# A transformer layer on eight cores: rounding, PSUM additions and a spill store reordered in the feed-forward part

### What is the reference?

```python
def _quantize(w):
    gamma = jnp.mean(jnp.abs(w))
    return jnp.clip(jnp.round(w / (gamma + EPS)), -1.0, 1.0)
def _bitlinear(x, w):
    return jnp.matmul(x, _quantize(w).T)

x = x + attn(_layernorm(x), ...)        # x: (8, 2048, 2048), 16 heads, causal
z = _layernorm(x)
x1, x2 = _bitlinear(z, w1), _bitlinear(z, w2)      # w1, w2: (5632, 2048)
x = x + _bitlinear(jax.nn.sigmoid(x1) * x2, w3)    # w3: (2048, 5632)
```

### What does the change do?

Three edits. POOL's queue waits for eight rounds (all quarters of units 0 and 1) before the stores of `x_t1`, and so before everything behind them. ScalarE does all four rounds ahead of `v5copy`. VectorE does `c22` and `u3` directly behind the fourth clip and its drain, and `bsum13` behind them.

```diff
         @blk.gpsimd
         def _(e):
+            e.wait_ge(s_rnd, 8)
             for i in range(2):
                 e.dma_start(xt1_hbm.ap()[i, :, :],
                             BBh[:, (4 + 4 * i) * 2048:(8 + 4 * i) * 2048]
@@ -1356,11 +1357,9 @@
                     if u % 2 == 1:
                         sigmoid(p, u - 1, 2)
                         sigmoid(p, u - 1, 3)
-                    rnd(J)
-                    rnd(J + 1)
-                    rnd(J + 2)
+                    for k in range(4):
+                        rnd(J + k)
                     v5copy(p, u)
-                    rnd(J + 3)
                     if u % 2 == 0:
                         sigmoid(p, u, 0)
                         sigmoid(p, u, 1)
@@ -1512,11 +1511,10 @@
                     u4(p, u)
                     clip(J + 3)
                     e.drain()
-                    if nxt:
-                        bsum13(u + 1)
                     c22(p, u)
                     u3(u)
                     if nxt:
+                        bsum13(u + 1)
                         e.drain()
                         bsum2(u + 1)
                     if u % 2 == 1:
```

### What did one profiled run look like?

One profiled execution on the slowest core, in us unless ns is written; L12 is line 12 of the kernel. 1 busy time (PEld: TensorE's weight loads), 2 busy tenths in 40 slices (PEclk: granted clock), 3 DMA queues, 4 the chain that ended last, 5 costly groups with the idle time before them and its releaser, 6 DMA issues.

```text
span 3247.9 us, 47450 instructions; the slowest of 8 cores (3236.1 to 3247.9 us)
## 1 busy us (share of the span) xinstructions
PE 2787.1 (86%) x15810; PEld 1341.6 (41%) x15810; DVE 1749.3 (54%) x2840; ACT 1549.4 (48%) x2082; POOL 310.4 (10%) x391
## 2 busy tenths in 40 slices
PE   4878988988765776758888988999999999999998
PEld 2434544544433333323333333444444444444444
DVE  4647777776542323346666665342266767672231
ACT  1216666666542333336666665443245555554332
POOL 0022221222200000000000000011100000000110
PEclk9989999999877888879999999999999999999999
DMA  9518999999997777767777777776665544555674
GB/s 220 123 41 170 184 184 182 180 178 179 169 163 148 227 205 215 224 208 234 228 233 231 236 226 172 231 238 197 183 190 168 166 156 160 170 163 175 199 211 147
DMA packets 440588, 610.13 MB, mean 188 GB/s; under 512 B 318208, under 2 KB 318208, under 8 KB 432928
## 3 DMA queue, kind: packets, MB, share of 16 engines
q1 hardware_dynamic: 411584, 500.83, 57.6%
q0 software_dynamic: 28768, 106.28, 14.2%
HBM read 513.44 MB, written 37.75 MB: 170 GB/s over the span
## 4 chain that ended last, share of the span: by engine, by line
PE 24%; ACT 10%; DVE 9%; issue 5%; DVEq 5%; DMA 3%; ACTq 0%; POOL 0%; SPq 0%; POOLq 0%
PE ps L1616 19%; ACT stg L1313 8%; PE ps L1583 6%; DVE wreg L1404 3%; DVEq L1520 3%; DMA stg<-w_p 3%; DVEq L1511 2%; DVE V L1436 2%; DVE ps L1441 2%; DVE ps L1445 1%; ACT ga L1347 1%; DVE U L1429 1%; ACT sg L1341 0%; DVE wreg L1408 0%; DVEq L1527 0%
## 5 line engine op out<-in xcount | busy, mean ns | idle before, releaser
L1313 ACT ACTIVATE stg<-stg,cst,tcol 128x1024 int32<-128x1024 f32 x528 | 635.6, 1238 | 378.2 <-DMA stg<-w_p 375.8
L1404 DVE TENSOR_SCALAR wreg<-stg 128x1024 f16<-128x1024 int32 x528 | 360.7, 692 | 698.4 <-ACT stg L1313 622.6
L1583 PE MATMUL ps<-BBh,wreg 128*128 128x512 f16 x2816 | 641.8, 381 | 20.2 <-DVE wreg L1404 11.2
L1583 PE MATMUL ps<-tb,wreg 128*128 128x512 f16 x2112 | 494.7, 384 | 113.7 <-DVE ps L1445 98.5
L1583 PEld LDWEIGHTS ps<-BBh,wreg 128*128 128x128 f16 x2816 | 275.6, 98 | 356.7 <-issue 28.8
L1616 PE MATMUL ps<-wreg,h_lo 128*128 128x512 f16 x1792 | 388.1, 379 | 0.0
L1583 PEld LDWEIGHTS ps<-tb,wreg 128*128 128x128 f16 x2112 | 203.0, 99 | 390.6 <-issue 166.7
L726 ACT ACTIVATE gb<-gb 128x1024 f32<-128x1024 f32 x180 | 191.5, 1064 | 242.2 <-DMA gb<-w_p 242.1
L1616 PEld LDWEIGHTS ps<-wreg,h_lo 128*128 128x128 f16 x1792 | 175.3, 98 | 211.5
L794 ACT ACTIVATE P<-ps,stat 128x1024 bf16<-128x1024 f32 x128 | 142.9, 1116 | 239.3 <-DVE stat L1007 239.3
L701 PE MATMUL ps<-wo,ot 128*128 128x512 bf16 x1024 | 241.3, 396 | 0.0
(11 more groups left out here) (120 smaller groups left out, 3216.7 us busy)
## 6 DMA issues: line engine op xcount, KB each, us to landing
stg<-w_p SPq DMA_DIRECT2D x528, 512.0 KB, 5.4
gb<-w_p SPq DMA_DIRECT2D x180, 512.0 KB, 4.7
ga<-w_p POOLq DMA_DIRECT2D x84, 512.0 KB, 6.0
xs<-x SPq DMA_DIRECT2D x16, 1024.0 KB, 6.3
xo<-x SPq DMA_DIRECT2D x16, 1024.0 KB, 12.1
x_new<-xo SPq DMA_DIRECT2D x16, 1024.0 KB, 9.0
xsl<-x_new POOLq DMA_DIRECT2D x64, 256.0 KB, 15.1
y<-xsl POOLq DMA_DIRECT2D x64, 256.0 KB, 4.4
```

The lines of the kernel that those rows point to most:

```text
L1313: e.activation(stgi[J % NSTG], stg[J % NSTG][:, :], AF.Relu, bias=cst[:, 2:3], scale=tcol[:, m:m + 1]).then_inc(s_rnd, 1)
L1404: e.tensor_scalar(dst, stgi[J % NSTG], 2.0, -1.0, op0=OP.min, op1=OP.add).then_inc(s_wq, 1)
L1583: ins = e.matmul(o, w[:, kc * 128:(kc + 1) * 128], x[:, :, kc * 128:(kc + 1) * 128], start=(fresh and kc == 0), stop=(kc == 7), skip_group ...
```

### How fast was the old version?

| | |
|---|---|
| three executions | 3253.93, 3355.19, 3366.1 us; median 3355.19 |
| the profiled execution | 3249.84 us |
| its span on the slowest core, and the range of the eight | 3247.9 us; 3236.1 to 3247.9 |
| its mean granted TensorE clock, eight cores | 0.948 to 0.953 |
| attention and its output projection | to about 1405 us |
| first up-projection, first to last product | 1416.8 to 2057.7 us |
| first down-projection | 2057.7 to 2361.6 us |
| second up-projection | 2361.6 to 2935.6 us |
| second down-projection | from 2935.6 us to the end |

### What was expected?

The prediction took product 4's wait for `u3` as TensorE's loss in both up-projections. First pass 85.7 - 6 - 10 - 3.5 = 66 and second pass 40 made 106 us off 3249.8: 3144 us, range 3118 to 3256.

### What happened to the run time?

Run time went down by 3.9%.

Over ten executions each, the changed kernel takes 3134.57 us by the median (3115.61 to 3474.25) and the one before 3266.47 us (3252.79 to 3492.73); the ratio of the undisturbed ones is 0.9608, 95% interval 0.9573 to 0.9642. The profiled execution took 3125.68 us (span 3124.1, core 3), 124.2 less than the profiled one before. My forecast was 3144.

The account below looks back on a forecast made before the run.

Parts of the forecast that it names:

- What bounds it: Up-projections: TensorE's idle time stands ahead of product 4, ended by `u3`, 64.1 us first pass, 34.4 second; stall would go.
- Floors: Both up-projections: seven gapless products, 12.1 us a unit, last step 10.4; 506.5 us first pass, 518.6 second.
- The second pass: Second up-projection: 559.0 us down to 518.6, one more stall of 1.06 gone, 1 us left for small waits; 40 us gained.
- The first pass, mis-sized: First up-projection: 85.7 us could go, less 6 for a stall, 10 for loads, 3.5 for the start; 66 us gained.
- The loads' term: First up-projection: denser loads at 268 GB/s cost 0.25 us a unit, 10 us; bounds nothing to 45 us.
- The stall's term: First up-projection: the late-load stall around the threshold sum's store stays; slack takes perhaps 2 us of 8, 6 stay.
- The start: First units: later store starts product 4 of unit 0 18 us earlier, then ScalarE's chunk wait gives it back; 3.5 us lost.
- One answer for two edits: Up-projections: rounding ahead and moved sums forecast together; `u3` becomes 2.3 us early and product 4's stall is gone.
- A: First pass: loads become the bound, 13.2 us a unit, 3179 us; chance 0.12.
- B: Up-projections: another wait replaces the removed one; if half the stalls stay, 53 us gained, 3197 us; chance 0.08.
- C: Feed-forward part: denser matmuls lower the granted clock; up-projections at 0.8 give 3410 us; chance 0.05.
- D: Start: ScalarE's stop behind the chunk is longer because stores are slower, 15 to 20 us; 3160 us; chance 0.05.

Follow-up runs that it names:

- three_chunks: Changed kernel loading only the first three of w3's 84 chunks, all 84 sums still done over those buffers; feed-forward part 1704.4 us, ratio to before 0.9646.
- wait_only: Kernel before with only POOL's wait for eight rounds ahead of the stores added; feed-forward part 1833.2 us, ratio to before 1.0019.
- act6: Changed kernel with six added ScalarE copies of 128x512 ahead of each bank copy; feed-forward part 1804.6 us, ratio to before 0.9927.

### Why was the prediction right, and where it was off?

The result, 3125.68 us for the profiled execution, lies 18 us under the forecast of 3144 and inside the range.

*What bounds it.* The reading that product 4's wait for `u3` is the loss, and that it would go completely, holds: 98.5 us of waits became 0.1.

*Floors.* 12.1 us a unit was reached: on core 3 the first pass lies 3.4 us above its floor and the second 0.6 us under mine (518.0 against 518.6, from rounding seven products to 12.1 us). The second pass gave 41.0 and its first product 4 another 1.2 (1.06 of it the idle time in the earlier trace rows), against 40 forecast.

*The first pass, mis-sized.* I took 16 us off for loads (10) and for one long stall (6). Core 3 has 3.4 for both, and that is partly luck.

The loads' term was wrong: nothing, the bound on the low side, was the truth. At 269 GB/s (268 forecast) they landed after 6.7 us, not 7 to 8, TensorE was busy for 400.00 of 400 us on every core, and three_chunks shows that taking the chunks away changes nothing beyond the spread.

The stall's term was about right, for a core with bad luck. It shrank from 5.97 to 0.95 us on core 3, but not by slack alone: the small store of the threshold's sum landed after 7.8 us there and no load near it after more than 13.1, where in the kernel before these were 12.2 and 19.0. On core 1, whose loads took up to 20.3 us, 8.2 us of stall are left at the same place, and on core 5 (25.4 us) 11.9. Over the sixteen cores of the changed kernel's two profiles the first stretch lies between 0.5 us under and 15.8 above the floor, 4.0 above by the median; on the three cores where it is 10 or more above, stalls of 7.6 us and more stand 15 to 35 us behind that store.

*The start.* Forecast: given back, with 3.5 us lost. On core 3 product 4 of unit 1 is 0.35 us later on the clock and 1.0 later from the block's start (1416.13 instead of 1416.8). The eighth round came 4 us later than I had it, the chunks landed 19.7 to 21.3 us behind their request instead of 23.5 and more, and the two about cancelled; ScalarE stopped for 18.0 us and TensorE for 13.6, where I had said 20. Core 3's start is the longest of its profile, though. By the median of the cores the stretch from the first product to product 4 of unit 1 is 45.8 us before and 46.9 with the wait alone, and 41.4 without the wait and 43.1 and 44.3 with it, once the rounding and the additions are moved. So the wait costs 1 to 3 us here, as forecast, and the other two edits give some 4 in the start, which the forecast did not count. Without the wait the rest of the pass is 4 to 5 us longer (515.2 us), and why isn't known; by ratios and in sum the wait is worth nothing (wait_only 1.0019).

Together, on core 3: 82.3 + 41.0 + 1.2 - 1.0, and 0.7 from an attention part that ended earlier; behind the last product 4 0.3 us were lost, and outside the span 0.4 gained. That is the 124.2 measured. Against the forecast that is 18 us more: 12.6 from the two terms of the first pass (3.4 instead of 16), 2.5 from the start, 2.2 from the second pass (42.2 instead of 40) and 0.8 from outside these stretches.

*One answer for two edits.* The forecast took the rounding and the moved additions together. That hid that they aren't two halves. From the start of `u4` to the end of `u3` it takes 5.9 us before, 4.8 with the additions moved, 3.9 with the rounding moved, 2.75 with both, and product 4 needs it within about 5.0 (2617.35 to 2622.38 in the earlier trace rows). Rounding ahead carries all of it that the times can show; the additions on top buy margin that hardly anything here uses (with the rounding alone TensorE still waits 0 to 2 us a core for `u3` in the first pass).

*The rivals.* A, loads as the bound, fell with three_chunks. B, another wait in the place of the old one, appears for the additions alone (8.0 us for the block sum), and in the changed kernel as 3.6 us for the bank copy. C, the clock: in the profiled execution it was 1.00 on all eight cores from 1500 to 1900 us and through the second up-projection, with TensorE busy throughout or nearly so (528.95 to 530.00 of 530 us). The Trainium skill ("TensorE: Matmul & The Clock Gate", Part 1) would have a die with three such cores at 13/16; the profile of this execution doesn't agree. A clock of that height does occur: in act6's profile cores 2 and 3 ran the second down-projection at 0.81, while cores 0 and 1 of the same die stood at 1.00, just as dense. Here are 200 us of core 2, then of core 0:

```profile
3020.00:3220.00 200.00, 200.00 (x765) 82.90 (x763) 41.53 (x62) 55.82 (x45) 18.64 (x33) 0.81 0.48 158
...
3020.00:3220.00 200.00, 200.00 (x928) 90.71 (x927) 56.34 (x84) 71.74 (x58) 27.38 (x47) 1.00 0.73 216
```

What brings it, no run here shows. D, a longer start, fell: the stop was 18.0 us.

### What carries over to other kernels?

Find the one operation for which the bounding engine waits, then count from the point at which its inputs really are ready to the point at which it is needed; a change that brings the path under that limit takes all of the stall, as the rounding did here, and a second one on the same path takes nothing more. A margin of a few tenths of a microsecond isn't one if its starting point hangs on another engine. When a transfer is moved back in a queue, look at what is behind it in that queue and who will wait for it: the earlier start here was real, 14 us, and all of it was spent waiting for the 0.5 MB that had been pushed behind 4 MB. And read more than the slowest core before you call a term of a sum right or wrong: here one core's first pass lay 3.4 us above its floor and another's 15.8.

### What did the runs show that I had not expected?

Eight cores moved 259 to 269 GB/s each over 400 us in a steady pattern, with loads landing after 6.7 us by the median on core 3, hardly later than at 231 GB/s (6.2 us). About two thirds of TensorE's waits that the first pass still has stand 15 to 35 us behind one store of 128 numbers, the threshold's sum; whether that store is what delays the loads around it wasn't tried. And the attention part, which no edit touches, ended 53 us apart on the cores of one execution (the feed-forward part began at 1393.5 to 1446.9 us in the profile of three_chunks), so that a comparison of the slowest cores hides differences of 10 us that the feed-forward part alone shows.
